# Mixture-of-experts stages of an eight-core transformer block: shared-expert chunks moved beside the norms, norms on ScalarE, four places for gathered rows

### Which function is being tuned?

```python
def _expert(xf, w1, w3, w2):
    return silu(xf @ w1) * (xf @ w3) @ w2
def ffn(x, ...):                         # 4096 tokens, D=1024, hidden 512, 8 routed and 2 shared experts
    logits = xf @ router_w + router_b
    topk_vals, topk_idx = top_k(logits, 2)
    gates = softmax(the two chosen logits)      # 0 elsewhere
    routed = vmap(_expert)(xf, routed_w1, routed_w3, routed_w2)
    routed_out = einsum('etd,te->td', routed, gates)
    shared_out = vmap(_expert)(xf, shared_w1, shared_w3, shared_w2).sum(axis=0)
    return routed_out + shared_out
x = x + attn_a(layernorm(x))
x = x + ffn(layernorm(x), ...)
x = x + attn_b(layernorm(x))
x = x + ffn(layernorm(x), ...)
```

### What does the change do?

In the mixture stages: (1) the order of chunks becomes 0, 3, 7, 1, 2, 4, 5, 6 and the first three, not two, are computed ahead of the routed tiles. The matmuls of the first, and the first `shared_up` of the second, stand among the transposes and router products of the eight chunks. (2) The norm moves from VectorE to ScalarE, with its bias -mean*rstd made on GpSimd. (3) x is loaded row block by row block into three places; the first chunk's load is alone on the queues, and shared weights follow the second. (4) Three of the eight chunks' transposes are no longer stored and loaded again. (5) The first chunk's x plus shared part is stored early and loaded again in the last part. (6) Choosing stands beside the second chunk, the slots beside the second and third, and `table` now comes after all three `shared_down`, directly ahead of `turn(0)`. (7) Gathered routed rows have four places instead of two; the rows of all chunks are added in the order `LAST`, eight row blocks beside each of four chunks of the last part. In stage 2, `rstd` stands two steps behind the last statistics, and the norm two steps behind that.

```diff
-                SEQ = [NCH - 2, NCH - 1, *range(NCH - 2)]
-                FIRST = 2
+                SEQ = [0, 3, NCH - 1, 1, 2, 4, 5, 6]
+                FIRST = 3
+                LAST = [2, 1, 3, 4, 0, 5, 6, 7]
+                XPLACE = [0, 1, 2, 1, 2, 2, 2, 0]
...
+                def y_row(n_, ch):
+                    return (xout if n_ % 4 < 2 else xplaces[2])[:, 2 * (n_ % 2) + ch, :]
...
                 # TensorE
+                    turn_x(0)
+                    router(0)
                     shared_up(0, 0)
+                    turn_x(1)
                     shared_up(0, 1)
+                    router(1)
+                    turn_x(2)
+                    shared_down(0, range(0, 4))
+                    turn_x(3)
+                    shared_down(0, range(4, 8))
+                    router(2)
+                    router(3)
+                    turn_x(4)
+                    shared_up(1, 0)
+                    router(4)
+                    turn_x(5)
+                    router(5)
+                    turn_x(6)
+                    router(6)
+                    turn_x(7)
+                    router(7)
+                    shared_up(1, 1)
+                    shared_down(1, range(0, 4))
                     ranks()
-                    shared_up(1, 0)
-                    shared_down(0)
-                    shared_up(1, 1)
+                    shared_down(1, range(4, 8))
+                    shared_up(2, 0)
+                    shared_up(2, 1)
+                    shared_down(2)
                     table()
-                    shared_down(1)
                     turn(0)
                     tile_up(0)
...
                 # GpSimd
+                    for c in range(NCH):
+                        g.wait_ge(rstd_s, c + 1)
+                        g.tensor_scalar(rstdA[:, c % 2, 1, :], mvA[:, c % 2, :, 0], -1.0, None, ALU.mult)
+                        g.drain()
+                        g.tensor_tensor(rstdA[:, c % 2, 1, :], rstdA[:, c % 2, 1, :], rstdA[:, c % 2, 0, :],
+                                        ALU.mult).then_inc(nmr_p, 1)
...
-                        q = NT * SEQ[n_ // NT] + n_ % NT
-                        if n_ >= 2:
-                            g.wait_ge(yadd_v, n_ - 1)
+                        q = NT * SEQ[LAST[n_ // NT]] + n_ % NT
+                        if n_ >= 4:
+                            g.wait_ge(yadd_v, n_ - 3)
                         for ch in range(2):
                             g.indirect_dma_start(
-                                xout[:, 2 * (n_ % 2) + ch, :], None, Yd[:, :],
+                                y_row(n_, ch), None, Yd[:, :],
                                 bass.IndirectOffsetOnAxis(ap=slot_u[:, 32 * ch + q:32 * ch + q + 1], axis=0)
-                            ).then_inc(ygath[n_ % 2], 16)
+                            ).then_inc(gathered[n_ % 4], 16)
...
                 # VectorE
-                        for j in range(NT):
-                            i = v.tensor_scalar(xn2[slot][:, j, :], xf[slot][:, j, :], mvA[:, slot, j, 0:1],
-                                                rstdA[:, slot, j:j + 1], ALU.subtract, ALU.mult)
...
+                    rows_ = itertools.chain.from_iterable(routed_add(k) for k in LAST)
+                    def some_rows(n):
+                        for x in range(8):
+                            if (x + 1) * n // 8 > x * n // 8:
+                                next(rows_)
+                            yield True
+                    for k, beside_up, beside_down in ((FIRST, 6, 2), (FIRST + 1, 5, 3), (FIRST + 2, 6, 2),
+                                                      (FIRST + 3, 6, 2)):
+                        work = some_rows(beside_up)
+                        shared_hidden(k + 1, 0, work)
+                        shared_hidden(k + 1, 1, work)
+                        final(k, some_rows(beside_down))
+                    final(FIRST + 4)
...
                 # ScalarE
+                    def norm(c):
+                        s.wait_ge(nmr_p, c + 1)
...
+                        for j in range(NT):
+                            s.activation(xn2[c % 2][:, j, :], xplaces[XPLACE[c]][:, j, :], AF.Identity,
+                                         bias=rstdA[:, c % 2, 1, j:j + 1],
+                                         scale=rstdA[:, c % 2, 0, j:j + 1]).then_inc(xn_s, 1)
...
                 # SyncE, the queue of loads and stores
                     load_x(0)
+                    y.wait_ge(ld_x[0], 64)
                     load_x(1)
+                    shared_w13(0, 0)
+                    load_x(2)
+                    shared_w13(0, 1)
                     shared_w2(0, 0)
                     shared_w2(0, 1)
+                    store_xn(0)
+                    load_x(3, after=1)
+                    store_xn(1)
+                    store_xnT(1)
+                    load_x(4, after=2)
...
+                    load_x(5, after=4)
+                    y.wait_ge(early_v, 1)
+                    y.dma_start(out=chunk_rows(dsts[stage], 0), in_=xf[0]).then_inc(st_x[0], 16)
+                    store_xn(4)
+                    y.wait_ge(st_x[0], 16)
+                    load_x(7)
+                    store_xnT(4)
+                    load_x(6, after=5)
```

More of the change, by code:

```diff
@@ L1078, in x_row @@
                 def x_row(k, j):
-                    return xf[k % 3][:, j, :] if k % 3 < 2 else third[j // 2][:, j % 2, :]
+                    p = last_no[k] % 3
+                    return xf[p][:, j, :] if p < 2 else third[j // 2][:, j % 2, :]
                 def halves_of(t_, k):
@@ L1084, in halves_of, with xc_count, y_count @@
                             for c0 in (SEQ[k] * CH, SEQ[k] * CH + 256)]
-                def xc_count(k):
-                    return 32 * (k // 3 + 1) if k % 3 == 2 else 16 * (NCH // 2 + k // 3)
+                def xc_count(p):
+                    base = 64 * XPLACE.count(p % 3)
+                    return base + (32 * (p // 3 + 1) if p % 3 == 2 else 16 * (p // 3))
+                def y_row(n_, ch):
+                    return (xout if n_ % 4 < 2 else xplaces[2])[:, 2 * (n_ % 2) + ch, :]
+                def y_count(n_):
+                    return 16 * NSLOT * len(range(n_ % 4, NTL, 4)) + 32 * (n_ // 4 + 1)
                 def tok(i):
@@ L1105, in _ @@
                     t.wait_ge(ld_rw, 16)
-                    lb, ln_ = fills.take(("lg", stage), next_bank())
+                    lb, ln_ = fills.take(("lg", stage), 5)
                     t.wait_ge(drained[lb], ln_)
+                    early = itertools.cycle(range(5))
                     def router(c):
@@ L1146, in shared_up @@
                         if k >= FIRST:
-                            t.wait_ge(ld_xnT[k % 2], 16 * (k // 2))
+                            t.wait_ge(ld_xnT[k % 2], 16 * ((k - FIRST) // 2 + 1))
+                        elif s_ == 0:
+                            wait_xnT(t, stage, SEQ[k])
                         for hc in range(4):
                             for which in range(2):
-                                b, n = fills.take(("up", stage, u, hc, which), next_bank())
+                                b, n = fills.take(("up", stage, u, hc, which), next(early) if k < FIRST else next_bank())
                                 t.wait_ge(drained[b], n)
@@ L1153, in shared_up @@
                                     col = 4096 * which + 512 * ic + 128 * hc
-                                    i = t.matmul(pf[b][:, 0:512], W[:, w, col:col + 128], xnT[k % 2][:, ic, :],
+                                    i = t.matmul(pf[b][:, 0:512], W[:, w, col:col + 128], x_T(k)[:, ic, :],
                                                  start=(ic == 0), stop=(ic == 7))
                                 i.then_inc(filled[b], 1)
[L1158 to L1162, removed]
-                        for j in range(NT):
[L1164 to L1174, removed]
@@ new lines, in shared_down @@
+                    def shared_down(k, part=range(2 * NT)):
+                        if part[0] == 0:
+                            for s_ in range(2):
+                                if k in (0, FIRST):
+                                    t.wait_ge(ld_s2[s_], 16 * (1 + (k > 0)))
+                                hidden_ready(unit_s(k, s_))
+                        for j, dh in (divmod(x, 2) for x in part):
+                            b, n = fills.take(("out", stage, k, j, dh), next(early) if k < FIRST else next_bank())
+                            t.wait_ge(drained[b], n)
+                            for s_ in range(2):
+                                for hc in range(4):
+                                    col = 8192 + 1024 * hc + 512 * dh
+                                    i = t.matmul(pf[b][:, 0:512],
+                                                 Hs[:, h_place(k, s_), hc, 128 * j:128 * j + 128],
+                                                 W[:, place_of(k, s_), col:col + 512],
```

(180 more changed lines are left out.)

149 lines of the change are left out of this document (68 added, 81 removed).

### What did one profiled run look like?

The page is one execution under the profiler, slowest core; times in us unless marked ns, Lnnn a source line. Parts: engine busy times, 40 slices in busy tenths (PEclk is TensorE's granted clock), DMA queues, the critical chain, the costliest instruction groups (busy, mean ns, idle before and its releaser), DMA issues.

```text
span 3875.4 us, 72859 instructions; the slowest of 8 cores (3847.1 to 3875.4 us)
## 1 busy us (share of the span) xinstructions
PE 3332.6 (86%) x25492; PEld 1910.6 (49%) x25492; DVE 1340.6 (35%) x2397; ACT 1543.3 (40%) x2803; POOL 455.1 (12%) x479
## 2 busy tenths in 40 slices
PE   5999999349999997947899999899962899999888
PEld 3444444125777753424444454454432477776333
DVE  4444444445222235534332221211024532222445
ACT  1333323121333320103677797898952223333100
POOL 0000000001333312200000000000000033331221
PEclk8999999659999998978998998998875899999999
DMA  9367666673877778662111111010026567786874
GB/s 169 92 130 133 139 125 105 181 263 120 274 256 256 234 235 275 212 164 81 66 45 66 40 51 45 6 41 2 15 96 217 185 227 266 267 268 175 272 279 155
DMA packets 147029, 603.36 MB, mean 156 GB/s; under 512 B 29352, under 2 KB 29736, under 8 KB 131008
## 3 DMA queue, kind: packets, MB, share of 16 engines
q0 software_dynamic: 58384, 254.27, 26.5%
q1 hardware_dynamic: 88304, 344.45, 24.8%
HBM read 606.35 MB, written 213.94 MB: 212 GB/s over the span
## 4 chain that ended last, share of the span: by engine, by line
PE 74%; DMA 11%; DVE 7%; issue 4%; ACT 2%; DVEq 1%; POOL 1%; SPq 0%; ACTq 0%; POOLq 0%
PE pf L1223 14%; PE pf L1960 8%; PE pf L1154 7%; PE pf L1237 7%; PE pf L362 6%; PE pf L1986 5%; DMA xout<-Yd,f_slot 5%; PE pf L1170 4%; DMA xf<-Xa 4%; PE pf L485 3%; PE pb L2016 3%; PE pf L370 3%; PE pb L1932 3%; PE pb L1204 2%; PE pf L1969 1%
## 5 line engine op out<-in xcount | busy, mean ns | idle before, releaser
L2233 ACT ACTIVATE b_PT<-pf,alibi_sb 128x512 bf16<-128x512 f32 (+3 forms) x1657 | 885.0, 669 | 201.9 <-PE pf L1960 115.3
L1223 PE MATMUL pf<-f_xgT,f_W 128*128 128x256 bf16 x4992 | 557.7, 273 | 6.0 <-DVE f_xgT L1525 6.0
L1668 ACT ACTIVATE f_sA<-pf 128x512 bf16<-128x512 f32 x284 | 169.8, 598 | 930.9 <-PE pf L1154 482.5
L1223 PEld LDWEIGHTS pf<-f_xgT,f_W 128*128 128x128 bf16 x4992 | 488.1, 98 | 78.8 <-issue 6.6
L1538 DVE SCALAR_TENSOR_TENSOR f_Hs<-pf,f_sA 128x512 bf16<-128x512 f32 x284 | 195.5, 691 | 826.2 <-PE pf L1223 674.1
L1960 PE MATMUL pf<-xf,b_KT 64*128 64x512 bf16 (+3 forms) x1609 | 421.6, 376 | 46.0 <-ACT b_PT L2233 21.6
L1154 PE MATMUL pf<-xnT,f_W 128*128 128x512 bf16 x2048 | 449.4, 381 | 4.9 <-DVE f_Hs L1538 2.9
L1986 PEld LDWEIGHTS pf<-b_Vaug,b_PT 128*128 128x128 bf16 x5565 | 281.0, 101 | 241.0 <-issue 148.9
L1986 PE MATMUL pf<-b_Vaug,b_PT 128*128 128x65 bf16 x5565 | 339.6, 200 | 40.0 <-DVE b_Otok L2141 35.5
L1154 PEld LDWEIGHTS pf<-xnT,f_W 128*128 128x128 bf16 x2048 | 201.0, 98 | 249.4 <-issue 12.0
L1170 PE MATMUL pf<-f_W,f_Hs 128*128 128x512 bf16 x1024 | 250.4, 408 | 72.3 <-DVE f_Hs L1538 34.4
(11 more groups left out here) (248 smaller groups left out, 3405.0 us busy)
## 6 DMA issues: line engine op xcount, KB each, us to landing
Yd<-xout SPq DMA_DIRECT2D x156, 512.0 KB, 5.7
xf<-Xa SPq DMA_DIRECT2D x24, 2048.0 KB, 10.2
Xa<-xout SPq DMA_DIRECT2D x60, 512.0 KB, 3.0
ffw<-f_w POOLq DMA_DIRECT2D x10, 2048.0 KB, 27.1
xf<-x SPq DMA_DIRECT2D x32, 512.0 KB, 6.7
XnT<-xnT SPq DMA_DIRECT2D x16, 1024.0 KB, 10.3
f_W<-ffw SPq DMA_DIRECT2D x8, 2048.0 KB, 10.5
xf<-Xb SPq DMA_DIRECT2D x32, 512.0 KB, 6.0
```

The costliest lines, as they stand in the source:

```text
L1223: ins = t.matmul(pf[b][:, TS * hh:TS * hh + TS], W[:, i % 2, col:col + 128], xgT[:, i % 2, ic, :], start=(ic == 0), stop=(ic == 7), skip_g ...
L1668: s.activation(sA[:, q % 2, :], pf[b][:, 0:512], AF.Silu).then_inc(drained[b], 1)
L2233: ins = s.activation(PT[:, u % NP, qa:qb], pf[b][:, qa:qb], AF.Exp, bias=alibi_sb[:, col:col + 1])
```

### What were the times without the change?

| | before |
|---|---|
| Time, median of 3 runs | 3896.46 us (3879.64 to 4093.8) |
| Profiled execution, its own time | 3877.43 us |
| Profiled execution, span of the slowest core | 3875.4 us (all cores 3847.1 to 3875.4) |
| TensorE (PE) busy | 3332.6 us, 86% |
| ScalarE (ACT) busy | 1543.3 us, 40% |
| VectorE (DVE) busy | 1340.6 us, 35% |
| GpSimd (POOL) busy | 455.1 us, 12% |
| The chain that ended last | PE 74%, DMA 11%, DVE 7%, issue 4%, ACT 2% |
| Shares of that chain by line | shared experts L1154 7% and L1170 4%; gathered rows `xout<-Yd` 5%; load `xf<-Xa` 4% |

### What was predicted before the run?

It took a serial chain of ScalarE, GpSimd and queue to bound the openings, and bytes at 275 GB/s the last parts. Two stages times 43 us plus a few, about 90 off 3896, gave 3805 us, range 3755 to 3870.

### Did it help?

Change in run time: -3.0%.

The changed kernel takes 3773.76 us (median of 4 runs, 3767.55 at the least); the kernel before took 3892.56 us beside it (median of 4, 3879.64 at the least). The ratio is 0.970, with a 95% interval of 0.966 to 0.974: faster by 3%.

What follows compares the result with a forecast made beforehand.

Steps and rivals of the forecast that it cites:

- 10 us in the first part: Start of each mixture stage: 14 us of shared work saved against 8 us of new wait, net about 10 us.
- 30 to 35 us in the last: Last part of each mixture stage: a whole chunk, 41.5 us, goes; gathers overlapping adds let 30 to 35 be gained.
- a few us in stage 2: Stage 2, between the mixture stages: claimed to gain a few us, with no reason given.
- at 275 GB/s they need about 225 us, with 25 us for the first gather and the last store: Last part of a mixture stage: time its unchanged bytes need, against 290 us now.
- A floor of 250 us by bytes: Last part of a mixture stage: about 225 us for bytes at 275 GB/s plus 25 us for first gather and last store.
- the 62 MB counted: Last part of a mixture stage: 32 MB gathered and some 30 MB of x and transposes, said to stay.
- I expect the stretch itself to stay near 140 us: Opening of each mixture stage: 55 us of chunk work fits free TensorE time; ScalarE, GpSimd and queue chain sets the length.
- the forecast's own strongest way to the other side: ScalarE's one order lengthens the opening 50 us, gathers stay at 7.5 us a block: about 3950 us; slower given 0.06.
- 14 us saved: Behind the opening of each mixture stage: 69 us of shared work stand there instead of 83.
- 8 us of new wait for tokens: Behind the table's product (4.4 us): no `shared_down` is left to cover the gather of the first tokens, 8 us.

### Why was the prediction right in its total and wrong in its parts?

The forecast was 3805 us, in a range of 3755 to 3870, from two gains a stage: 10 us in the first part and 30 to 35 us in the last, and a few us in stage 2. The kernel took 3773.76 us, against 3892.56 before. The direction and the range held; of the parts, one had the wrong sign and two were too small. That the total fell into the range is in part luck: the first parts came out 62 us worse than forecast, the last parts about 73 us better and stage 2 some 17 us better.

**The main cause** is the last part of the mixture stages: TensorE has one chunk fewer of matmuls there, and it waits less between those that are left, because gathered rows have four places instead of two. In stage 3 that part fell from 293.3 to 221.2 us. Its matmuls at the full clock need 234.9 us before and 193.4 after; TensorE's waits and, by estimate, the lower clock that came with them cost 49.8 us before and 19.2 after. With two places put back alone they cost 53.0 us again, the last parts were 31 and 34 us longer and the kernel took 3838.96 us, about 65 us more; with four places put alone into the kernel before, they cost 17.9 us, and its last parts were 32 us shorter each. Measured by the least times, the places are about half of the kernel's gain of 112 us: 3879.64 us before, 3826.39 with the places alone, 3830.23 with all but the places, 3767.55 with both.

**The last part was mis-sized.** The step that failed: "at 275 GB/s they need about 225 us, with 25 us for the first gather and the last store", out of which 30 to 35 us of a chunk's 41.5 us were to be had. A floor of 250 us by bytes was not there: the parts took 231.7 and 221.2 us with more bytes than the 62 MB counted (68.3 MB in stage 3). The rate was taken from one window in which the DMA engines were at 0.85; over the whole part of stage 3 it was 237 GB/s at 0.69 before and 309 GB/s at 0.91 after. Places and the missing chunk were treated as one gain of at most 41.5 us. They add up, 31 to 34 us and 34 to 40 us, because both stand in TensorE's one order: the chunk takes out matmuls, the places take out waits between matmuls.

**The opening had the wrong sign.** The step that failed: "I expect the stretch itself to stay near 140 us", since TensorE was free there. Counted as the forecast counted it, from the first load of x to the first shared product behind the old opening, it went from 146 to 171 us on the cores shown; from the first statistics to the last router product, over all cores, from 135 to 158. Leaving seven eighths of the moved matmuls out gave back 9 to 12 us, at a lower granted clock that made the transposes on one core 6 us longer in all: the matmuls stand among transposes in TensorE's order, so they are not free though TensorE idles. Putting the second chunk's rstd (the factor 1/standard deviation of its norm) behind the first chunk's norm and copies gave back 5 to 7 us: ScalarE had the first norm wait for the second chunk's x. Letting loads go ahead of the norm before them gave back 3 to 5 us. These were run one at a time; that together they explain all 22 us was not tried. ScalarE's one order for norms, copies and Silu was the forecast's own strongest way to the other side, at 50 us a stage; how 50 us lead to its 3950 us is not worked out there.

**Behind the opening** the forecast had 14 us saved (69 us of shared work instead of 83) and 8 us of new wait for tokens, which leaves 6 us; "about 10" is more than these two terms give. The wait was 6.8 us on the core that the page shows, and in stage 3 the stretch fell by 4.2 us, to 88.3, so these terms were nearly right. In stage 1 it did not fall (93.3 us): on four cores it took 87.4 to 88.7 us, on the other four 96.0 to 101.2. On the core shown, one of those four, the granted clock was 0.79 from 880 to 920 us and 0.83 from 920 to 960, behind a window in which TensorE was busy 15.5 of 40 us; on a core with 87.9 us it was 1.00 and 0.91, behind 22.6 of 40. So the first part lost some 18 to 24 us a stage instead of winning 10. The move pays because the last part is shorter by more.

**Stage 2** was put at a few us. Its gain was 20 us between the two kernels, and with the old order put back alone it lost 15.4 us. The trace before already had the likely cause, six waits of ScalarE for statistics, 20 us in all; no row of stage 2's waits was read for the forecast. What the other 5 us are was not tried.

### What carries over to other kernels?

Read how full the DMA engines are before a rate is taken for a floor: a rate measured at a share of 0.85 is the rate of the present number of transfers in flight, and more places raised it. Idle time of an engine with a fixed order of instructions is not free room: what is put into it holds up whatever stands behind it, on that engine and on those that wait for it. When one engine's order holds both work and waits, taking out either shortens it and the gains add up; count the two apart, and run each change alone to learn how the gain divides.

### What did the runs show of the hardware?

How long a store takes to land varied fourfold. In the last part of stage 3 three stores of 1 and 2 MB took 30 us each, among gathers and other loads and stores, at a DMA share of 0.98 to 1.00. The store of the last chunk of stage 1, after the gathers had ended, took 7.70 us. But a store of 2 MB asked for at 3590.54 us took only 9.73 us, with gathers under way and a share of 0.99 in the ten us behind it. So full DMA engines alone do not make a store slow; what else does was not tried.

ScalarE's order of Silu, Ln and Exp costs table loads: the opening of stage 3 shows eight of 1.28 us up to the first Silu behind it, where the kernel before shows two. The chain of waits of the opening goes through some of them, for instance in stage 1 of the kernel after (line 1708 is the Ln, and the 1.28 us are its load):

```profile
761.25 1.28 ACT L1708
...
784.52 1.28 ACT L1708
...
852.80 1.28 ACT L1708
```

The Trainium skill, "ScalarE: Activation LUTs", section "What ACT_TABLE_LOAD costs", gives about 1283 ns for the load and a drain of about 1380 ns with it. The trace agrees on the load; the drain is not seen where the norms precede: in stage 3 the last norm ahead of a load ends at 2876.46 us, the load runs from 2876.48 to 2877.76, and the Silu starts at 2877.77. What the eight loads cost the opening was not measured by a run of its own.
